# Local attention on eight cores: the first head's probabilities turned at a step's head, one operation for both heads' maxima and reciprocals, one Ln and Exp for both norms

## The chip, the cores and the metric

The kernel runs on the eight cores of one Trainium2 chip, one program on all of them. Each core has five engines that work in parallel and meet at semaphores: TensorE (PE, matrix products; PEld are its weight loads), VectorE (DVE), ScalarE (ACT), GpSimd (POOL) and SyncE (SP), which issues transfers. The metric is the device time in microseconds (us) of the slowest core; lower is better.

## The reference

Two layers are computed on 2048 tokens of 128 channels: a state-space layer with a gated output, a mixture of experts, a causal attention, and last a stack of six blocks of local attention and feed-forward. Only the local attention is touched. Cut to what matters:

```
for i in range(6):                                   # DEPTH
    x = attn_layer(shift_tokens(x), Wqkv[i], ...) + x
    x = ffn_layer(shift_tokens(x), ...) + x

def attn_layer(x, Wqkv, qs, ksc, Wo):                # 16 heads of 64
    q, k, v = split(x @ Wqkv)
    q = l2norm(q) * qs;  k = l2norm(k) * ksc         # t / max(norm, 1e-12)
    q = q * cos * scale + rotate_half(q) * sin * scale
    k = k * cos * inv   + rotate_half(k) * sin * inv
    # 32-token windows; a query sees its own window and the one before
    p = softmax(where(mask, -max, q k^T * 8.0))
    return (p v) @ Wo
```

## The kernel before

The last six blocks run one after the other; each core keeps a window of 512 tokens (its own 256 and a shrinking halo), channels on the partitions. Block l (here "layer l", 0 to 5) is one call of `windowed_attention` and one of `feed_forward`. Queries go in chunks: layers 0 and 1 have 8 chunks (4 "pairs"), layers 2 to 5 have 6 chunks (3 pairs). The softmax of one head covers 4 groups of 86 or 82 columns, or 3 groups of 92 to 75.

`windowed_attention` is a software pipeline written out by hand. A unit is two heads; there are 8 units (0 to 7) in a layer, and steps t = -4 to 8. In step t every engine works on several units, in the order of its own loop. The numbers in brackets are lines of the kernel before:

- PE (1119): `project(t+4)` (products of q and k, 1025), `project_values` (two of the 12 or 16 value products, 1037; they are all made by step 1 or 3), `turn(t, 0)` (transposes of the first head's probabilities, 1087), `score(t+2)` (mask 1067, scores 1073), `attend(t)` (1102), `turn(t, 1)`, `norms_k(t+4)` (1045), `project_out` (1113, from step 4), `norms_q(t+4)` (1054).
- ACT (1197): `copy_out(t-1)` (1193), `square(t+4)` (1154), value copies (1145), `invert_k(t+3)` (Ln and Exp over all keys, 1162, 1164), `invert_q(t+3)` (the same on 6 or 8 columns, 1172, 1174), `exponentials(t+2)` for both heads (1184; each group also reads its sum).
- DVE (1285): `invert_sums(t+1)` for each head (1274), `multiply(t+4)` (four products with the rotary tables, 1236), value copy (1221), `copy_turned(t, 0)` (1282), `maximum(t+2)` for each head (1261 and `neg_max` 1265), `finish_keys(t+3)` (`k_rot`, 1245), `scale_queries(t+3)` (`q_scale`, 1254), `copy_turned(t, 1)`.
- POOL (1328): `normalise(t+1, 0)` (1321), `add_products(t+3)` (`k_sum` 1313, `q_rot` 1315, after the transfers of `swapped`), `normalise(t+1, 1)`, and in steps 0 to 3 of layers 0 to 4 `scale_table` (938).
- SP: the four transfers of `swapped` for a unit once its four products are there.

Transposes use one PSUM bank, `t_ps`, which the even value products use too; `o_ps` serves the odd value products and `attend`. The scores of the two heads stand in two neighbouring banks, `s_ps`. Before a transpose PE waits for the values of the step:

```
pe.wait_ge(sem.normalised, 2 * n + part + 1)
wait(pe, sem.turned_copied, 2 * n + part)
pe.wait_ge(sem.v_copied[0], values_by(u))
```

Of the kernel before, what the change touches and what calls it, by code (L numbers as in the profile page):

```python
# [953 lines left out]
def windowed_attention(nc, r, sem, l):  # L954
# [8 lines left out]
    s_ps, t_ps, o_ps = r.banks[4:6], r.banks[6], r.banks[7]  # L963
    VS = 2 * lay.chunks
# [31 lines left out]
    with nc.Block() as block:  # L996
# [21 lines left out]
        def _(pe):  # L1018
            def project(u, which):
                n = unit(u)  # L1020
                for i in which:
                    bank, x0, semaphore = ((k_banks[n % 2], k0, sem.k_logged), (q_banks[n % 2], s0, sem.q_logged))[i]

                    wait(pe, semaphore, n - 1)
                    pe.matmul(bank[:, 0:WIN - x0], r.w_qk[s][:, i, u * P:(u + 1) * P], r.ys[:, x0:WIN], start=True, stop=True  # L1025
                              ).then_inc(sem.projected, 1)

            def project_values(j):
# [5 lines left out]
                if u > 0:  # L1034
                    pe.wait_ge(*((sem.turned_copied, 2 * unit(u)), (sem.out_copied, slot(u)))[j % 2])
# [11 lines left out]
            def norms_q(u):  # L1047
# [4 lines left out]
                for c in range(lay.chunks):  # L1052
                    jj, odd = c // 2, c % 2
                    mm = pe.matmul(q_banks[n % 2][64 * odd:64 * odd + 64, jj:jj + lay.pairs + 1:lay.pairs], r.sq_q[:, n % 2, s0 + c * qc:s0 + c * qc + 64],
# [25 lines left out]
            def turn(u, part):  # L1080
# [4 lines left out]
                pe.wait_ge(sem.v_copied[0], values_by(u))  # L1085
# [33 lines left out]
            for t in STEPS:  # L1119
                if there(t + 4):  # L1120
# [3 lines left out]
                if there(t):  # L1124
                    turn(t, 0)
# [13 lines left out]
        def _(act):  # L1139
# [16 lines left out]
            def invert_k(u):  # L1156
# [5 lines left out]
                act.activation(r.inv_k[:, k0:WIN], k_banks[n % 2][:, 0:nk], ACT.Ln, bias=r.tiny[:, 0:1], scale=float(2 ** 20)).then_inc(sem.k_logged, 1)  # L1162
                act.wait_ge(sem.k_logged, n + 1)
                act.activation(r.inv_k[:, k0:WIN], r.inv_k[:, k0:WIN], ACT.Exp, bias=r.half_shift[:, 0:1], scale=-0.5).then_inc(sem.k_inverted, 1)

            def invert_q(u):
                n = unit(u)
                cols = slice(0, lay.chunks)
                act.wait_ge(sem.q_norm_made, n + 1)

                wait(act, sem.q_scaled, n - 1)
                act.activation(r.inv_q[:, n % 2, cols], q_banks[n % 2][:, cols], ACT.Ln, bias=r.tiny[:, 0:1], scale=float(2 ** 20)).then_inc(sem.q_logged, 1)
                act.wait_ge(sem.q_logged, n + 1)
                act.activation(r.inv_q[:, n % 2, cols], r.inv_q[:, n % 2, cols], ACT.Exp, bias=r.half_shift[:, 0:1], scale=-0.5
                               ).then_inc(sem.q_inverted, 1)
# [20 lines left out]
            for t in STEPS:  # L1196
# [18 lines left out]
        def _(dve):  # L1215
# [754 lines left out]
```

## Time and profile before

| | |
|---|---|
| median of three executions | 1087.39 us (1083.45 to 1112.76) |
| profiled execution | 1088.87 us |
| its span, slowest core (core 1) | 1087.1 us; the other cores 1064.4 to 1082.7 us |
| mean granted PE clock of core 1 | 0.829 of full speed; other cores 0.835 to 0.857 |
| busy: PE, DVE, ACT, POOL | 811.0, 698.6, 535.6, 258.2 us (75, 64, 49, 24 %) |
| first attention unit to last of the six layers | 552.8 to about 1071 us of the span |

The page of the profile is of core 1. Busy shares are of the whole span; the six attention blocks fill only part of its second half. A granted clock of 1.00 is 2.4 GHz, 0.50 is 1.2 GHz, and a value between is a mean over a stretch. In timeline rows the first number is the start, the second the duration in us; a duration contains some overlap with the next row of the same engine, so lengths of a chain are best taken as differences of starts. In brackets stands how long the engine was idle ahead of the row, and what released it.

### The profile page before, as it was taken

How to read it: one execution, taken by the hardware profiler on the slowest of the kernel's cores; microseconds unless marked ns; L12 is line 12 of the kernel's file. 1: busy time of each engine (PE TensorE's matmuls, PEld its weight loads, DVE VectorE, ACT ScalarE, POOL GpSimd, SP SyncE). 2: the span in 40 equal slices, each digit the busy share in tenths (PEclk: the TensorE clock that was granted, in tenths of full speed). 3: DMA queues.
4: the chain of work that ended last, by engine and by line, in shares of the span. 5: the costliest groups of instructions: out<-in, count | busy, mean ns of one | idle time of the engine just before them, and what ended most of it. 6: DMA issues, size and time to landing. Idle time of an engine off the chain costs nothing. (4 is left out here: it accounts for less than half of the span.)

```text
span 1087.1 us, 17815 instructions; the slowest of 8 cores (1064.4 to 1087.1 us)
## 1 busy us (share of the span) xinstructions
PE 811.0 (75%) x6075; PEld 423.8 (39%) x6075; DVE 698.6 (64%) x1676; ACT 535.6 (49%) x1511; POOL 258.2 (24%) x294
## 2 busy tenths in 40 slices
PE   2500541696774899999978979998987887887886
PEld 1200530132410223223234554565555455555565
DVE  4599569778476778785057746654674664664674
ACT  2400220455400355556748836763773664674683
POOL 1900009300010000000016503530460351261240
PEclk9855676587655799999979997886888988988998
DMA  4000000400355000000034105200620620420220
GB/s 133 1 0 0 1 1 0 138 1 1 98 64 57 1 1 2 1 1 1 2 94 109 37 1 144 70 18 10 157 52 1 146 62 2 129 66 4 46 46 5
DMA packets 31581, 46.26 MB, mean 43 GB/s; under 512 B 6610, under 2 KB 26995, under 8 KB 30596
## 3 DMA queue, kind: packets, MB, share of 16 engines
q1 hardware_dynamic: 29460, 44.07, 17.1%
q10 hardware_dynamic: 1968, 1.05, 0.4%
q8 instruction: 49, 0.80, 0.3%
q14 instruction: 40, 0.33, 0.1%
q0 software_dynamic: 64, 0.01, 0.0%
HBM read 24.31 MB, written 2.10 MB: 24 GB/s over the span
## 5 line engine op out<-in xcount | busy, mean ns | idle before, releaser
L817 DVE TENSOR_REDUCE part_max<-psum 128x1 f32<-128x512 f32 (+3 forms) x256 | 147.2, 633 | 48.9 <-PE psum L714 41.8
L810 ACT ACTIVATE weights<-psum 128x936 f32<-128x936 f32 (+3 forms) x128 | 110.8, 884 | 130.2 <-PE psum L736 116.3
L1184 ACT ACTIVATE probs<-psum,neg_max,q_scale 128x86 f32<-128x86 f32 (+5 forms) x320 | 129.7, 422 | 45.6 <-DVE neg_max L1265 45.5
L714 PE MATMUL psum<-k_all,q_all 96*128 96x512 bf16 (+3 forms) x256 | 103.4, 427 | 35.9 <-DMA q_all<-query_parts 12.3
L1236 DVE TENSOR_TENSOR products<-psum,tabs 128x464 f32<-128x464 f32 (+5 forms) x192 | 89.5, 525 | 53.0 <-ACT sq_k L1154 43.1
L1025 PE MATMUL psum<-ys,w_qk 128*128 128x464 f32 (+5 forms) x192 | 82.1, 556 | 11.1 <-PEq L1349 8.6
L1321 POOL TENSOR_TENSOR probs<-probs,inv_sums 128x344 f32<-128x344 f32 (+5 forms) x96 | 63.7, 665 | 106.5 <-DVE inv_sums L1274 77.0
L1325 POOL MEMSET products<- 128x64 f32 x6 | 0.9, 152 | 366.3 <-POOLq L1806 249.4
L1037 PE MATMUL psum<-w_v,ys 128*86 128x512 f32 (+5 forms) x160 | 85.4, 661 | 0.0
L736 PE MATMUL psum<-q_all,k_all 99*128 99x468 bf16 (+3 forms) x256 | 82.4, 353 | 1.2 <-ACT weights L810 0.9
L714 PEld LDWEIGHTS psum<-k_all,q_all 96*128 96x128 bf16 x256 | 25.5, 101 | 129.9 <-DVE part_max L817 99.5
L1102 PE MATMUL psum<-turned_sb,v_win 86*64 86x54 f32 (+5 forms) x1280 | 55.5, 231 | 27.6 <-DVE turned_sb L1282 26.9
L1282 DVE COPY turned_sb<-psum 86x512 f32<-86x512 f32 (+5 forms) x96 | 56.9, 592 | 28.2 <-PE psum L1087 28.0
L1313 POOL TENSOR_TENSOR k_sum<-products,swapped 128x464 f32<-128x464 f32 (+5 forms) x48 | 47.2, 984 | 105.4 <-DMA swapped<-products 84.5
L472 PE MATMUL psum<-wexp,hT 128*128 128x512 f32 x64 | 47.8, 837 | 32.2 <-ACT scaled_exp L536 32.2
L1184 ACT ACTIVATION_READ_ACCUMULATOR probs<-psum,neg_max,q_scale 128x1 f32 x320 | 65.7, 205 | 0.0
L260 PE MATMUL psum<-bcT,y_osc 128*128 128x128 f32 x32 | 7.4, 317 | 77.0 <-DVE y_osc L363 77.0
L1087 PE MATMUL psum<-ident,probs 128*86 128x128 f32 (+5 forms) x320 | 56.6, 294 | 10.8 <-ACT v_win L1145 5.9
L1102 PEld LDWEIGHTS psum<-turned_sb,v_win 86*64 86x64 f32 (+5 forms) x1280 | 49.2, 142 | 38.7 <-DVE turned_sb L1282 36.9
L536 ACT ACTIVATE scaled_exp<-psum,select 128x128 f32<-128x128 f32 x128 | 34.7, 383 | 53.7 <-DVE select L507 40.5
L938 POOL TENSOR_SCALAR tabs<-base_tab,qk_scale 128x512 f32<-128x512 f32 x24 | 37.5, 1565 | 97.8 <-POOLq L560 97.8
L754 PE MATMUL psum<-weights,v_flat 128*32 128x468 f32 (+3 forms) x512 | 59.4, 537 | 0.0
(238 smaller groups left out, 1609.7 us busy)
## 6 DMA issues: line engine op xcount, KB each, us to landing
w_qk<-in_w_qk SPq DMA_DIRECT2D x6, 1024.0 KB
swapped<-products SPq DMA_DIRECT2D x32, 116.0 KB, 2.3
swapped<-products SPq DMA_DIRECT2D x32, 108.0 KB, 2.3
swapped<-products SPq DMA_DIRECT2D x32, 98.0 KB, 2.3
w_v<-in_w_v SPq DMA_DIRECT2D x6, 512.0 KB
wo<-in_w_out SPq DMA_DIRECT2D x6, 512.0 KB
swapped<-products SPq DMA_DIRECT2D x32, 90.5 KB, 2.2
swapped<-products SPq DMA_DIRECT2D x32, 81.5 KB, 2.2
```

Of the source, the lines that this page charges most:

```text
L714: mm = pe.matmul(bank[:, 0:keys], r.q_all[0:MAX_ROW, h, qt * P:(qt + 1) * P], r.k_all[0:MAX_ROW, h, kb * BT:kb * BT + keys], start=True, s ...
L736: mm = pe.matmul(bank[:, q0:BT], r.k_all[:, head, kt * P:(kt + 1) * P], r.q_all[:, head, q0:BT], start=True, stop=not diag, skip_group_che ...
L754: mm = pe.matmul(acc[32 * a:32 * a + V_COLS, q0:BT], r.v_flat[:, v0:v0 + V_COLS], r.weights[:, (2 * j + a // 2) % 4, a % 2, q0:BT], start= ...
L810: act.activation(r.weights[:, i % 4, :, q0:BT], r.pairs[i % 2][:, :, q0:BT], ACT.Exp).then_inc(sem.exp_done, 1)
L817: dve.tensor_reduce(r.part_max[:, a, qt, kb:kb + 1], max_bank(m, i)[1][:, 0:max_keys(qt, kb)], AX.X, ALU.max).then_inc(sem.part_max_done, 1)
L1025: pe.matmul(bank[:, 0:WIN - x0], r.w_qk[s][:, i, u * P:(u + 1) * P], r.ys[:, x0:WIN], start=True, stop=True).then_inc(sem.projected, 1)
L1037: pe.matmul(v_bank(j)[0:kc, :], r.ys[:, first:first + kc], r.w_v[s][:, half * BT:(half + 1) * BT], start=True, stop=True).then_inc(sem.v_m ...
L1102: mm = pe.matmul(o_ps[64 * part:64 * part + 64, c * qc:(c + 1) * qc], r.v_win[0:kc, c, head * DH:(head + 1) * DH], r.turned_sb[0:kc, part, ...
L1184: e = act.activation(r.probs[:, n % 3, part, g * kc:(g + 1) * kc], s_ps[part][:, g * kc:(g + 1) * kc], ACT.Exp, bias=r.neg_max[:, n % 2, i ...
L1236: dve.tensor_tensor(r.products[:, n % 2, j, x0:WIN], bank[:, 0:WIN - x0], r.tabs[:, s, j, x0:WIN], ALU.mult).then_inc(sem.multiplied, 1)
L1282: dve.tensor_copy(r.turned_sb[0:kc, part, 0:cols], t_ps[0:kc, 0:cols]).then_inc(sem.turned_copied, 1)
L1321: pool.tensor_tensor(probs, probs, r.inv_sums[:, n % 2, of_head(part)].unsqueeze(2).to_broadcast([P, lay.pairs, kc]), ALU.mult).then_inc(s ...
```

## The change

- `turn(t, 0)` on PE and `copy_turned(t, 0)` on DVE become the first thing of a step. The transposes of the first head then wait for the values of the step before (`values_by(u - 1 + part)`), and the even value product waits for the new copy.
- `maximum` for each head becomes `maxima`: one reduction over both banks, one `neg_max`; all exponentials of a unit wait for it. `invert_sums` becomes one reciprocal for both heads, after all exponentials of the unit, and both `normalise` wait for it.
- The squared sums of the queries go into columns behind those of the keys in the same bank, and one Ln and one Exp cover both (`invert_norms`). The q bank is free once its squares and products are made.

```
@@ tensor @@
             for t in STEPS:
+                if there(t):
+                    turn(t, 0)
                 if there(t + 4):
                     project(t + 4, range(2))
                 for j in values_in(t):
                     project_values(j)
-                if there(t):
-                    turn(t, 0)
                 if there(t + 2):
                     score(t + 2)
...
-                if u > 0:
-                    pe.wait_ge(*((sem.turned_copied, 2 * unit(u)), (sem.out_copied, slot(u)))[j % 2])
+                if u >= 0 and j % 2 == 0:
+                    pe.wait_ge(sem.turned_copied, 2 * unit(u) + 1)
+                if u > 0 and j % 2 == 1:
+                    pe.wait_ge(sem.out_copied, slot(u))
...
-                pe.wait_ge(sem.v_copied[0], values_by(u))
+                pe.wait_ge(sem.v_copied[0], values_by(u - 1 + part))
@@ scalar @@
+            def invert_norms(u):
                 n = unit(u)
                 act.wait_ge(sem.k_norm_made, n + 1)
+                act.wait_ge(sem.q_norm_made, n + 1)
                 wait(act, sem.k_final, n)
+                wait(act, sem.q_scaled, n)
+                cols = slice(0, nk + lay.chunks)
+                act.activation(r.inv[:, cols], k_banks[n % 2][:, cols], ACT.Ln, bias=r.tiny[:, 0:1], scale=float(2 ** 20)).then_inc(sem.norms_logged, 1)
+                act.wait_ge(sem.norms_logged, n + 1)
+                act.activation(r.inv[:, cols], r.inv[:, cols], ACT.Exp, bias=r.half_shift[:, 0:1], scale=-0.5).then_inc(sem.norms_inverted, 1)
...
-                act.wait_ge(sem.neg_max_ready, 2 * n + part + 1)
+                act.wait_ge(sem.neg_max_ready, n + 1)
@@ vector @@
-            def maximum(u, part):
+            def maxima(u):
                 n = unit(u)
+                dve.wait_ge(sem.scored, 2 * n + 2)
+                dve.tensor_reduce(r.row_max[:, n % 2, heads].rearrange("p (a g) -> p a g", a=2),
+                                  r.scores[:, :, 0:lay.cols].rearrange("p a (g k) -> p a g k", k=kc), AX.X, ALU.max).then_inc(sem.max_ready, 1)
...
-            def invert_sums(u, part):
+            def invert_sums(u):
                 n = unit(u)
+                dve.wait_ge(sem.exponentiated, 2 * n + 2)
+
+                wait(dve, sem.normalised, 2 * (n - 1))
+                dve.reciprocal(r.inv_sums[:, n % 2, heads], r.sums[:, n % 2, heads]).then_inc(sem.sums_inverted, 1)
...
             for t in STEPS:
+                if there(t):
+                    copy_turned(t, 0)
                 if there(t + 1):
-                    invert_sums(t + 1, 0)
-                    invert_sums(t + 1, 1)
+                    invert_sums(t + 1)
...
                 copy_values(values_in(t))
-                if there(t):
-                    copy_turned(t, 0)
                 if there(t + 2):
-                    maximum(t + 2, 0)
-                    maximum(t + 2, 1)
+                    maxima(t + 2)
@@ gpsimd @@
             def normalise(u, part):
                 n = unit(u)
-                pool.wait_ge(sem.sums_inverted, 2 * n + part + 1)
+                pool.wait_ge(sem.sums_inverted, n + 1)
```

The order on DVE in a middle step of layer 0 (reciprocals of unit t+1 to the second turned copy), before:

```order
L1274 RECIPROCAL inv_sums<-sums 128x4 x2
L1236 TENSOR_TENSOR products<-psum,tabs 128x464 x2
L1236 TENSOR_TENSOR products<-psum,tabs 128x432 x2
L1221 COPY v_win<-psum 86x512
L1282 COPY turned_sb<-psum 86x512
L1261 TENSOR_REDUCE row_max<-psum 128x4
L1265 SCALAR_TENSOR_TENSOR neg_max<-row_max,q_scale 128x4
L1261 TENSOR_REDUCE row_max<-psum 128x4
L1265 SCALAR_TENSOR_TENSOR neg_max<-row_max,q_scale 128x4
L1245 SCALAR_TENSOR_TENSOR k_rot<-inv_k,k_sum 128x464
L1254 TENSOR_SCALAR q_scale<-inv_q 128x8
L1282 COPY turned_sb<-psum 86x512
```

The same place of the changed kernel, where the first row holds the second copy of step t-1 and the first copy of step t:

```order
L1279 COPY turned_sb<-psum 86x512 x2
L1271 RECIPROCAL inv_sums<-sums 128x8
L1235 TENSOR_TENSOR products<-psum,tabs 128x464 x2
L1235 TENSOR_TENSOR products<-psum,tabs 128x432 x2
L1220 COPY v_win<-psum 86x512
L1259 TENSOR_REDUCE row_max<-psum 128x8
L1263 SCALAR_TENSOR_TENSOR neg_max<-row_max,q_scale 128x8
L1244 SCALAR_TENSOR_TENSOR k_rot<-inv,k_sum 128x464
L1253 TENSOR_SCALAR q_scale<-inv 128x8
```

The first turned copy has left the place between the value copy and the maxima, and stands ahead of the reciprocal, whose two instructions are one. On PE, one middle step of layer 0 before, from the projections of unit t+4:

```order
L1025 MATMUL psum<-ys,w_qk 128x464
L1025 MATMUL psum<-ys,w_qk 128x432
L1037 MATMUL psum<-w_v,ys 86x512 x2
L1087 MATMUL psum<-ident,probs 86x128 x4
L1067 MATMUL psum<-mask_bf,ident_bf 128x344 x2
L1073 MATMUL psum<-k_rot,q_rot 54x86 x16
L1102 MATMUL psum<-turned_sb,v_win 64x54 x16
L1087 MATMUL psum<-ident,probs 86x128 x4
L1045 MATMUL psum<-sq_k,ones_head 128x464
L1054 MATMUL psum<-pair_sum,sq_q 64x2 x8
```

And in the changed kernel:

```order
L1095 MATMUL psum<-ident,probs 86x128 x4
L1031 MATMUL psum<-ys,w_qk 128x464
L1031 MATMUL psum<-ys,w_qk 128x432
L1045 MATMUL psum<-w_v,ys 86x512 x2
L1075 MATMUL psum<-mask_bf,ident_bf 128x344 x2
L1081 MATMUL psum<-k_rot,q_rot 54x86 x16
L1110 MATMUL psum<-turned_sb,v_win 64x54 x16
L1095 MATMUL psum<-ident,probs 86x128 x4
L1053 MATMUL psum<-sq_k,ones_head 128x464
L1062 MATMUL psum<-pair_sum,sq_q 64x2 x8
```

The first four transposes now stand ahead of the projections and values; nothing is added or taken away on PE.

## Rows read from the trace of the kernel before

**Rows 1.** Page, part 5: line, engine, operation | busy, mean ns | idle before, releaser.
```profile
L1184 ACT ACTIVATE probs<-psum,neg_max,q_scale 128x86 f32<-128x86 f32 (+5 forms) x320 | 129.7, 422 | 45.6 <-DVE neg_max L1265 45.5
L1087 PE MATMUL psum<-ident,probs 128*86 128x128 f32 (+5 forms) x320 | 56.6, 294 | 10.8 <-ACT v_win L1145 5.9
L1102 PE MATMUL psum<-turned_sb,v_win 86*64 86x54 f32 (+5 forms) x1280 | 55.5, 231 | 27.6 <-DVE turned_sb L1282 26.9
```
**Rows 2.** Busy time by stretch: length, PE, PEld, DVE, ACT, POOL, PE clock, DMA, GB/s.
```profile
603.42:611.79 8.37, 8.03 (x108) 4.76 (x105) 6.14 (x16) 7.01 (x24) 5.25 (x5) 1.00 0.25 59
674.00:711.80 37.80, 37.23 (x409) 21.88 (x407) 26.31 (x66) 28.59 (x99) 22.91 (x23) 0.81 0.29 70
799.71:806.77 7.06, 6.05 (x84) 4.06 (x81) 4.82 (x15) 5.44 (x20) 4.52 (x5) 0.83 0.24 57
870.00:881.90 11.90, 11.76 (x85) 6.88 (x86) 5.75 (x18) 5.85 (x20) 5.29 (x6) 0.59 0.30 72
888.09:894.36 6.27, 4.97 (x81) 3.57 (x78) 4.53 (x15) 5.29 (x19) 3.71 (x5) 1.00 0.26 62
```
**Rows 3.** Timeline, ACT, one step of layer 0: start, duration, instruction, idle before.
```profile
603.42 0.42 ACT L1184 ACTIVATE probs<-psum,neg_max,q_scale 128x86 f32<-128x86 f32 x1 [0.94 <-DVE neg_max L1265]
...
606.64 0.54 ACT L1193 COPY attn<-psum 128x432 f32<-128x432 f32 x1
607.04 0.60 ACT L1154 ACTIVATE sq_k<-psum 128x464 f32<-128x464 f32 x1
...
610.55 0.30 ACT L1174 ACTIVATE inv_q<-inv_q,half_shift 128x8 f32<-128x8 f32 x1
611.79 0.42 ACT L1184 ACTIVATE probs<-psum,neg_max,q_scale 128x86 f32<-128x86 f32 x1 [0.94 <-DVE neg_max L1265]
```
**Rows 4.** Timeline, DVE, the same step.
```profile
607.73 2.21 DVE L1236 TENSOR_TENSOR products<-psum,tabs 128x464 f32<-128x464 f32 x4 [0.75 <-ACT sq_k L1154]
609.86 0.68 DVE L1221 COPY v_win<-psum 86x512 f32<-86x512 f32 x1
610.46 0.68 DVE L1282 COPY turned_sb<-psum 86x512 f32<-86x512 f32 x1
611.06 0.50 DVE L1261 TENSOR_REDUCE row_max<-psum 128x4 f32<-128x344 f32 x1
```
**Rows 5.** Timeline, DVE, layer 3, step 3.
```profile
893.25 0.55 DVE L1282 COPY turned_sb<-psum 87x384 f32<-87x384 f32 x1
893.72 0.41 DVE L1261 TENSOR_REDUCE row_max<-psum 128x3 f32<-128x261 f32 x1
894.17 0.16 DVE L1265 SCALAR_TENSOR_TENSOR neg_max<-row_max,q_scale 128x3 f32<-128x3 f32 x1
```
**Rows 6.** Timeline, POOL and DVE, where their work overlaps (layers 0, 0, 3, 3).
```profile
570.21 1.16 POOL L1313 TENSOR_TENSOR k_sum<-products,swapped 128x464 f32<-128x464 f32 x1 [5.52 <-DMA swapped<-products]
570.49 0.90 DVE L1265 SCALAR_TENSOR_TENSOR neg_max<-row_max,q_scale 128x4 f32<-128x4 f32 x1
869.24 1.56 POOL L938 TENSOR_SCALAR tabs<-base_tab,qk_scale 128x512 f32<-128x512 f32 x1
870.10 0.16 DVE L1265 SCALAR_TENSOR_TENSOR neg_max<-row_max,q_scale 128x3 f32<-128x3 f32 x1
```
**Rows 7.** Timeline, PE waits in step 0 of layers 0 and 1; DVE in layer 3.
```profile
583.58 0.61 PE L1087 MATMUL psum<-ident,probs 128*86 128x128 f32 x4 [1.86 <-ACT v_win L1145]
683.63 0.55 PE L1102 MATMUL psum<-turned_sb,v_win 82*64 82x50 f32 x5 [0.57 <-DVE turned_sb L1282]
859.62 1.14 DVE L1245 SCALAR_TENSOR_TENSOR k_rot<-inv_k,k_sum 128x362 f32<-128x362 f32 x1 [2.78 <-POOL k_sum L1313]
```
**Rows 8.** Timeline, ACT, DVE and PE in step 6 of layer 3.
```profile
905.34 0.46 ACT L1193 COPY attn<-psum 128x330 f32<-128x330 f32 x1
905.60 0.54 DVE L1282 COPY turned_sb<-psum 87x384 f32<-87x384 f32 x1
906.24 0.91 PE L1102 MATMUL psum<-turned_sb,v_win 87*64 87x55 f32 x24 [1.25 <-DVE turned_sb L1282]
```

More of the change, by code:

```diff
@@ L963, in windowed_attention @@
     s_ps, t_ps, o_ps = r.banks[4:6], r.banks[6], r.banks[7]
+    heads, norms = slice(0, lay.chunks), slice(nk, nk + lay.chunks)
     VS = 2 * lay.chunks
@@ L1021, in project @@
                 for i in which:
-                    bank, x0, semaphore = ((k_banks[n % 2], k0, sem.k_logged), (q_banks[n % 2], s0, sem.q_logged))[i]
-                    wait(pe, semaphore, n - 1)
+                    bank, x0 = ((k_banks[n % 2], k0), (q_banks[n % 2], s0))[i]
+                    if i == 0:
+                        wait(pe, sem.norms_logged, n - 1)
+                    else:
+                        wait(pe, sem.squared, 2 * (n - 2) + 2)
+                        wait(pe, sem.multiplied, 4 * (n - 2) + 4)
                     pe.matmul(bank[:, 0:WIN - x0], r.w_qk[s][:, i, u * P:(u + 1) * P], r.ys[:, x0:WIN], start=True, stop=True
@@ L1053, in norms_q @@
                     jj, odd = c // 2, c % 2
-                    mm = pe.matmul(q_banks[n % 2][64 * odd:64 * odd + 64, jj:jj + lay.pairs + 1:lay.pairs], r.sq_q[:, n % 2, s0 + c * qc:s0 + c * qc + 64],
+                    mm = pe.matmul(k_banks[n % 2][64 * odd:64 * odd + 64, nk + jj:nk + jj + lay.pairs + 1:lay.pairs], r.sq_q[:, n % 2, s0 + c * qc:s0 + c * qc + 64],
                                    r.pair_sum[:, :], start=True, stop=True, skip_group_check=True)
@@ L1110, in project_out @@
                     if j == OUT_ORDER[0]:
-                        pe.wait_ge(sem.k_logged, unit(UNITS - 1))
+                        pe.wait_ge(sem.norms_logged, unit(UNITS - 1))
                     mm = pe.matmul(k_banks[0][:, 0:nq], r.wo[s][:, j, :], r.attn[:, j, 0:nq], start=j == OUT_ORDER[0], stop=j == OUT_ORDER[-1],
@@ L1154, in square @@
                     act.activation(to[:, n % 2, x0:WIN], bank[:, 0:WIN - x0], ACT.Square).then_inc(sem.squared, 1)
-            def invert_k(u):
+            def invert_norms(u):
                 n = unit(u)
                 act.wait_ge(sem.k_norm_made, n + 1)
+                act.wait_ge(sem.q_norm_made, n + 1)
                 wait(act, sem.k_final, n)
[L1162 to L1175, printed above, removed]
+                wait(act, sem.q_scaled, n)
[3 more added lines that the diff above has]
+                act.activation(r.inv[:, cols], r.inv[:, cols], ACT.Exp, bias=r.half_shift[:, 0:1], scale=-0.5).then_inc(sem.norms_inverted, 1)
             def exponentials(u, part):
                 n = unit(u)
-                act.wait_ge(sem.neg_max_ready, 2 * n + part + 1)
+                act.wait_ge(sem.neg_max_ready, n + 1)
                 wait(act, sem.turned, 2 * (n - 3) + part + 1)
@@ L1204, in _ @@
                 if there(t + 3):
-                    invert_k(t + 3)
-                    invert_q(t + 3)
+                    invert_norms(t + 3)
                 if t < 0:
@@ L1240, in finish_keys @@
                 n = unit(u)
-                dve.wait_ge(sem.k_inverted, n + 1)
+                dve.wait_ge(sem.norms_inverted, n + 1)
                 dve.wait_ge(sem.summed, 2 * n + 1)
                 wait(dve, sem.scored, 2 * (n - 1))
-                dve.scalar_tensor_tensor(r.k_rot[:, n % 2, k0:WIN], r.inv_k[:, k0:WIN], 1e12, r.k_sum[:, k0:WIN], ALU.min, ALU.mult
+                dve.scalar_tensor_tensor(r.k_rot[:, n % 2, k0:WIN], r.inv[:, 0:nk], 1e12, r.k_sum[:, k0:WIN], ALU.min, ALU.mult
                                          ).then_inc(sem.k_final, 1)
@@ L1651, in program @@
         r.pairs = [psum[:, 0:2, :], psum[:, 2:4, :]]
+        r.scores = psum[:, 4:6, :]
         r.d = ins
@@ L1825, in program @@
                     r.sq_k = sb(f"sq_k{l}", [P, 2, WIN], within=a)
-                    r.inv_k = sb(f"inv_k{l}", [P, WIN], within=a)
-                    r.inv_q = sb(f"inv_q{l}", [P, 2, 8], within=a)
+                    r.inv = sb(f"inv{l}", [P, WIN], within=a)
                     r.q_scale = sb(f"q_scale{l}", [P, 2, 8], within=a)
```

22 lines of the change are left out of this document (6 added, 16 removed).

## The prediction, on record before the changed kernel ran

> **What bounds the kernel now.** I read the page's list of costly groups first, for who waits in the attention blocks. ScalarE's exponentials are led by 45.6 us of idle time, nearly all until VectorE's `neg_max`; PE's `attend` products by 27.6 us, 26.9 of it until `turned_sb`; PE's transposes by 5.9 us until the value copy [rows 1]. So the three engines wait for one another, and the question is which loop closes the step. The windows tell this per stretch. In a middle step of layer 0 (8.37 us, clock 1.00) PE is busy 8.03, ACT 7.01, DVE 6.14 us; in layer 1 at clock 0.81 PE is busy 37.23 of 37.80 us; in layer 3, step 3, with no value products left, it is busy 4.97 of 6.27 us [rows 2].
>
> The timelines then show the loop at full clock. ScalarE's exponentials run from 603.42 to 606.64 (3.22 us), `copy_out` 0.40, the square of k from 607.04; DVE's products start at 607.73 (0.69 later), the value copy at 609.86 (2.13), the turned copy at 610.46 (0.60), the reduction at 611.06 (0.60), and the next exponentials at 611.79 (0.73) [rows 3, 4]. The sum is 3.22 + 0.40 + 0.69 + 2.13 + 0.60 + 0.60 + 0.73 = 8.37 us, the whole step, with no gap. PE, though busiest, has 0.34 us to spare. Where the clock is low PE closes the step instead.
>
> **The change part by part.** Sums are made against the profiled execution (1088.87 us, span 1087.1); the median of the runs is 1.5 us lower.
>
> *(1) Turned copy out of the loop, joint reduction in.* The copy of the first head leaves the chain: 0.60 us with four pairs, 893.72 - 893.25 = 0.47 with three [rows 4, 5]. At a step's head it lies beside DVE's wait for the exponentials and for the square (the 0.75 us in front of the products alone [rows 4]); without that cover it would cost the same 0.47 to 0.60 again. The joint reduction is in no row. A reduction of 344 elements takes 0.50, one of 261 takes 0.41 [rows 4, 5]: 0.09/83 = 1.08 ns an element. So 688 elements take 0.50 + 344 x 0.00108 = 0.87, and 522 take 0.69 us. The first `neg_max` comes later by 0.37 or 0.28 us. Bounds: not below the time of the 344 or 261 elements alone (0 extra), not above two whole reductions (+0.50, +0.41). I take the slope. Net for steps 0 to 3 where this loop closes the step: 0.37 - 0.60 = -0.23 and 0.28 - 0.47 = -0.19. With layer 0 (4 steps), layers 3 and 4 (3 each, step 1 runs at a low clock) and layer 5 (4): -0.92 - 1.9 = -2.8 us.
>
> *(2) Steps -2 and -1.* There is no turned copy yet to remove, and the reduction is longer all the same. Twelve such steps; two (step -1 of layers 3 and 4) hide it behind a late `k_sum`, as `k_rot` waited 2.78 us for it [rows 7], and one (step -2 of layer 0) behind a `neg_max` held until GpSimd is through [rows 6]. Left: 3 x 0.37 + 6 x 0.28 = +2.8 us.
>
> *(3) Steps 4 and 5.* Here units follow each other through the scores: mask products wait for the last exponentials. Step 5 pays the reduction: 2 x 0.37 + 4 x 0.28 = +1.9 us. In step 4 ScalarE was the late one; without `invert_q` (its Exp is 0.30 us [rows 3], the Ln taken as the same, so some 0.6) it is early, and `neg_max` decides. But GpSimd now starts its normalising only after all exponentials of a unit, some 1.6 us (half of 3.22) later, so `k_sum` or `q_rot` runs when `neg_max` wants to start. Price between -0.2 (ScalarE's lead, less the reduction) and +1.0 (a whole `k_sum`, 1.16); I take +0.4, nearest to half an operation. Six layers: +2.4 us.
>
> *(4) Step 6.* Today the turned copy stands behind the last reciprocal and starts at 905.60, ending 906.14; `attend` starts at 906.24. It also needs `copy_out`, which ends at 905.80 [rows 8]. With the copy early, `copy_out` is next: 0.34 us saved, some 0.4 with four pairs; six layers -2.4 us. All that comes behind moves with it.
>
> *(5) Stretches where PE closes the step.* No PE instruction is added or removed, so only its waits can go. In step 0 the transposes waited 1.86 us for a value copy that ScalarE makes after its squares [rows 7]; the new wait asks for the step before's. This is 5.9 us in four waits [rows 1], about 1.35 each in the other three layers that have it. In layer 0 it gives nothing, as the loop of (1) is next. In layers 3 and 4 a low clock follows at once (11.76 of 11.90 us busy at 0.59 [rows 2]), so PE's earlier start is kept: about -1.5 us each. In layers 1 and 2 the 0.57 us wait of `attend` [rows 7] goes: -0.6 each. In layer 2, steps 2 and 3, 1.01 of 7.06 us is PE idle at clock 0.83 [rows 2]; the loop of (1) there is near the 6.27 us of layer 3, so -0.8 and, with a shorter step before it, -0.5. Sum: -3.0 - 1.2 - 1.3 = -5.5 us. The new order has its own wait: the transposes at the head need the second turned copy, queued on DVE behind maxima, `k_rot` and `q_scale`. I estimate that copy some 2.4 us behind the start of the reduction, and PE at least 2.9 us of work behind the scores in layer 0; it fits.
>
> *(6) GpSimd in the short steps.* In layers 2 to 5 the normalising of the second head ends about when `neg_max` starts. I take four collisions of 0.4: +1.6 us, between 0 and 16 x 0.7.
>
> *(7) Nothing.* Fewer reciprocals and `neg_max` (0.16 us each [rows 5]) stand behind the first `neg_max` or in DVE's idle time; the joint Ln and Exp wait for the query norms, which PE makes a step ahead; the other `normalise` waits are for the next step's transposes, now 1.8 us nearer but still most of a step away.
>
> Sum: -2.8 + 2.8 + 1.9 + 2.4 - 2.4 - 5.5 + 1.6 = -2.0 us, or 1086.9 us against the profiled execution and 1085.4 against the median.
>
> **A rule weighed.** A `neg_max` that started while `k_sum` ran took 0.90 us and ended with it, where it takes 0.16 alone; but one that ran within a `scale_table` operation (869.24 for 1.56 us) took 0.16 [rows 5, 6]. The Trainium skill says (GPSIMD Engine Reference, section 8, Key points) that GpSimd shares its SBUF interfaces with VectorE and contends with VectorE instructions that have two SBUF inputs; `neg_max` has two. By that sentence every GpSimd operation would hold it; the trace agrees for `k_sum` and not for `scale_table`.
>
> **The rivals.**
> - *R1, GpSimd's later work holds `neg_max` in most steps: slower.* For it: the 0.90 us row, and that GpSimd's chain starts 1.6 us later in every step. Against it: in layer 0 POOL is busy only 5.25 of 8.37 us, 1.57 of them the harmless table operation. Price: about 0.5 us (half of 1.16, less the gap) in each of up to 44 steps; the sum above has 10 such events. It turns to slower than before at some 14. With 30, +10 us more: 1095 to 1097; with `scale_table` holding it too (20 steps), about the same again, 1100 as the far end.
> - *R2, PE's waits are worth what they show: faster.* All 26.9 + 5.9 us of [rows 1] go, and a PE that idles less in steps 0 and 1 keeps its full clock in layers 3 and 4: an 11.9 us stretch at 0.59 would take about 7 to 8, -4 each. Against: the loop through ScalarE and DVE, gapless, lets go of 0.2 us a step. A half of it: 1072 to 1078.
> - *R3, the clock.* It differs among cores by 0.829 to 0.857 with the same program; steps of another shape may lose it in one more place, as layer 3 did: +4 us, 1090.
> - *R4, the joint reduction costs two whole ones, plus a fixed part for the second bank.* +0.13 x 44 = +6 us: 1091.
>
> **How the numbers follow.** Chances: the forecast (1078 to 1089) 0.5; R1 0.2; R2 0.17; R3 and R4 0.13. The range takes R2 down to 1071 and R1 up to 1098, and leaves out the far ends. About 2% (21.7 us) is what a measurement of this kernel can tell from no change. Faster by that means below 1065.6, only R2 in full: 0.03. Slower means above 1109.1: R1 at its far end together with R3, 0.03. Within: 0.94.
>
> **What would show it.** In the changed profile: layer 0's middle steps at 8.1 to 8.2 us; the joint reduction 0.87 and 0.69 us; no wait for `v_win` ahead of the transposes and little for `turned_sb` ahead of `attend` in steps 0 to 3; PE waiting instead at the head, or for products ahead of the norms; `neg_max` over 0.16 us in about ten units, most in step 4; two short ScalarE instructions fewer per unit. Wrong if the reduction is not on the slope, if many `neg_max` are held, or if low-clock stretches come or go.

## The result, and the profile after

The changed kernel is slower: 1095.54 us median (1091.01 to 1124.77, 20 runs) against 1087.82 us (1079.63 to 1112.76, 20 runs); the ratio to before is 1.0077, interval 1.0053 to 1.0101. That is some 8 us more, where 2 us less was forecast. Some executions of either kernel run with the cores of one die at a lower granted clock and take some per cent longer; ratios and their intervals leave these out, medians do not. The profiled execution of the changed kernel took 1094.16 us, span 1092.4 us on core 2.

The page, part 5, of the changed kernel, for the groups of [rows 1] and the two that wait most anew:

```profile
L1184 ACT ACTIVATE probs<-psum,neg_max,q_scale 128x86 f32<-128x86 f32 (+5 forms) x320 | 130.7, 425 | 68.5 <-DVE neg_max L1263 68.5
L1279 DVE COPY turned_sb<-psum 86x512 f32<-86x512 f32 (+5 forms) x96 | 57.2, 596 | 71.1 <-PE psum L1095 70.6
L1316 POOL TENSOR_TENSOR probs<-probs,inv_sums 128x344 f32<-128x344 f32 (+5 forms) x96 | 64.3, 675 | 133.9 <-DVE inv_sums L1271 128.1
L1110 PE MATMUL psum<-turned_sb,v_win 86*64 86x54 f32 (+5 forms) x1280 | 56.4, 233 | 27.6 <-DVE v_win L1220 13.3
L1095 PE MATMUL psum<-ident,probs 128*86 128x128 f32 (+5 forms) x320 | 59.4, 304 | 12.2 <-issue 6.5
```

The wait of the transposes for `v_win` is gone, as the edit says. But `attend` is idle 27.6 us as before ([rows 1]). 13.3 us of it are now a wait for the odd value copy, which frees the bank that it writes; before, 26.9 us were for `turned_sb`. ScalarE's idle time until `neg_max` rose from 45.5 to 68.5 us, part of it the 0.6 us a unit that its shorter work leaves.

The middle step of layer 0 does what was worked out. ScalarE and DVE of the changed kernel, timeline, one step (compare [rows 3, 4]):

```profile
606.38 0.43 ACT L1184 ACTIVATE probs<-psum,neg_max,q_scale 128x86 f32<-128x86 f32 x1 [1.20 <-DVE neg_max L1263]
...
614.53 0.43 ACT L1184 ACTIVATE probs<-psum,neg_max,q_scale 128x86 f32<-128x86 f32 x1 [1.21 <-DVE neg_max L1263]
```

```profile
612.84 0.68 DVE L1220 COPY v_win<-psum 86x512 f32<-86x512 f32 x1
613.44 0.86 DVE L1259 TENSOR_REDUCE row_max<-psum 128x8 f32<-128x688 f32 x1
614.33 0.17 DVE L1263 SCALAR_TENSOR_TENSOR neg_max<-row_max,q_scale 128x8 f32<-128x8 f32 x1
```

The step is 614.53 - 606.38 = 8.15 us (8.37 before, 8.14 by the sum), and the joint reduction takes 0.86 us (0.87 by the slope). So the loss lies elsewhere. The table gives the length of each step, the time from the first exponential of a unit to that of the next, as the median of the eight cores of one profiled execution. The last column has what the prediction's terms come to:

| step (layers) | before | changed | what the terms said of the difference |
|---|---|---|---|
| -1 (0, 1, 5) | 7.35, 7.15, 5.49 | 7.72, 7.49, 5.73 | +0.37, +0.37, +0.28 |
| 0 (0, 1, 3, 5) | 7.95, 7.75, 6.42, 5.96 | 8.04, 7.83, 6.51, 5.73 | -0.23 in 0, -0.6 in 1, -0.19 in 5 |
| 1 (0, 1, 2, 3, 4) | 8.35, 8.12, 8.32, 6.99, 9.92 | 11.10, 11.62, 6.91, 9.92, 6.41 | -0.23 in 0; -1.5 each in 3 and 4, step 0 included |
| 2 (0, 3, 5) | 8.37, 6.23, 5.63 | 8.13, 6.02, 5.42 | -0.23, -0.19, -0.19 |
| 4 + 5 (0 to 5) | 11.04, 10.77, 8.80, 8.56, 8.57, 8.28 | 11.50, 11.21, 9.84, 9.55, 9.98, 10.57 | +0.7 each |

Three things stand out: step 1 lost about 3 us in layers 0, 1 and 3 (and won 3.5 in layer 4 and 1.4 in layer 2); step 0 gained nothing except in layer 5; steps 4 and 5 cost 6.6 us in sum instead of 4.3. The windows of the changed kernel (columns as in [rows 2]): step 1 of layer 0 on core 0 and on core 2, and step 1 of layer 1 on core 2:

```profile
582.34:594.74 12.40, 12.40 (x109) 7.40 (x109) 6.41 (x13) 6.65 (x22) 6.03 (x6) 0.66 0.23 57
590.02:598.16 8.14, 7.53 (x98) 4.47 (x98) 5.89 (x13) 6.46 (x23) 5.27 (x6) 1.00 0.29 70
687.72:700.17 12.45, 12.45 (x108) 7.26 (x107) 6.23 (x13) 6.52 (x22) 5.83 (x6) 0.63 0.27 62
```

The same step of layer 0 takes 8.14 us at clock 1.00 and 12.40 at 0.66, and at the low clock PE has no idle time in it. Ahead of each of the three PE pauses once, in step 0 (its timeline on core 0, core 2, core 2):

```profile
581.14 1.93 PE L1110 MATMUL psum<-turned_sb,v_win 86*64 86x54 f32 x16 [2.37 <-DVE v_win L1220]
588.83 1.11 PE L1110 MATMUL psum<-turned_sb,v_win 86*64 86x54 f32 x16 [2.37 <-DVE v_win L1220]
686.54 1.75 PE L1110 MATMUL psum<-turned_sb,v_win 82*64 82x50 f32 x16 [2.25 <-DVE v_win L1220]
```

So the pause does not decide alone: in layer 0, behind one pause of 1.98 to 2.38 us, six cores lose clock (11.1 to 12.5 us) and two keep it (8.1); in layer 1, behind 2.25 us, all eight lose some (9.2 to 12.5). In the kernel before PE waited longer in sum, but in two parts: in layer 0 five cores wait 1.86 and 0.90 us and take 8.34 us in step 1. The other three, whose first wait was 1.92, 2.42 or 2.75 us, take 12.3 to 12.4.

Steps 4 and 5 of the short layers have a low clock too. Both steps of layer 3: before on core 2, changed on core 1 and on core 2:

```profile
876.65:885.22 8.57, 8.00 (x146) 5.83 (x141) 6.42 (x21) 7.13 (x30) 5.38 (x7) 1.00 0.20 45
890.23:899.46 9.23, 6.95 (x129) 5.25 (x130) 6.74 (x14) 6.80 (x28) 6.24 (x7) 1.00 0.18 43
892.98:904.10 11.12, 9.15 (x117) 7.03 (x118) 6.35 (x14) 6.85 (x29) 6.94 (x8) 0.69 0.13 30
```

At full clock the two steps lost 0.66 us, near what was forecast; at 0.69 they lost 2.55. Of the 32 pairs of these steps (layers 2 to 5, eight cores) 2 are under clock 0.9 before and 20 in the changed kernel. In layers 0 and 1, at 1.00, they lost 0.46 and 0.44 us.

And the reason why step 0 gained nothing in layers 0 to 4: GpSimd and DVE of the changed kernel, timeline, in steps 0 and 1 of layer 0 and step 3 of layer 3 (line 938 is `scale_table`):

```profile
588.55 0.75 POOL L1316 TENSOR_TENSOR probs<-probs,inv_sums 128x344 f32<-128x344 f32 x1
589.29 1.56 POOL L938 TENSOR_SCALAR tabs<-base_tab,qk_scale 128x512 f32<-128x512 f32 x1
...
597.37 1.55 POOL L938 TENSOR_SCALAR tabs<-base_tab,qk_scale 128x512 f32<-128x512 f32 x1
...
891.14 0.95 POOL L1308 TENSOR_TENSOR k_sum<-products,swapped 128x362 f32<-128x362 f32 x1 [1.37 <-DVE products L1235]
892.04 0.88 POOL L1310 TENSOR_TENSOR q_rot<-products,swapped 128x330 f32<-128x330 f32 x1
```

```profile
589.49 0.50 DVE L1263 SCALAR_TENSOR_TENSOR neg_max<-row_max,q_scale 128x8 f32<-128x8 f32 x1
...
597.96 0.17 DVE L1263 SCALAR_TENSOR_TENSOR neg_max<-row_max,q_scale 128x8 f32<-128x8 f32 x1
...
892.08 0.87 DVE L1263 SCALAR_TENSOR_TENSOR neg_max<-row_max,q_scale 128x6 f32<-128x6 f32 x1
```

The last `neg_max` ends with `q_rot`, as in [rows 6]. The first starts 0.20 us after a `scale_table` operation and is 0.33 us longer than the second, which starts 0.59 us after one. This is regular: on the eight cores 39 `neg_max` start 0.16 to 0.33 us after the start of a `scale_table`, and each ends 0.69 to 0.72 us after it; none that starts 0.57 us or more after it is longer than 0.17 us. Six that start within 0.04 us of one are not held (0.20 us at most). So `scale_table` does hold it, but not beyond 0.7 us after its own start, and the row of 0.16 us in [rows 6] started 0.86 us into one. Layer 5 has no `scale_table` in step 0, and there the step gained its 0.23 us. In the kernel before no `neg_max` of steps 0 and 5 was over 0.25 us on any core; in the changed one (six layers, eight cores) 38 of 48 are in step 0 and 27 of 48 in step 5. In all 16 of the 48 of a core are held, 4.9 us in sum (means of the eight cores); before it were 15 of 96 with 5.2 us, in other steps.

### The profile page after: what moved, and what is told of

Same layout as the page of the kernel before. It is cut to its first block and busy times, and to the rows that moved or that the text cites. A ratio compares the mean times of both kernels' runs of the same rounds, so it can differ in the third digit from the quotient of the medians.

```text
span 1092.4 us, 17535 instructions; the slowest of 8 cores (1072.8 to 1092.4 us)
## 1 busy us (share of the span) xinstructions
PE 804.8 (74%) x6075; PEld 423.7 (39%) x6075; DVE 694.2 (64%) x1532; ACT 516.6 (47%) x1415; POOL 258.8 (24%) x294
## 3 DMA queue, kind: packets, MB, share of 16 engines
q10 hardware_dynamic: 1968, 1.05, 0.5%
## 5 line engine op out<-in xcount | busy, mean ns | idle before, releaser
L1184 ACT ACTIVATE probs<-psum,neg_max,q_scale 128x86 f32<-128x86 f32 (+5 forms) x320 | 130.7, 425 | 68.5 <-DVE neg_max L1263 68.5
L1031 PE MATMUL psum<-ys,w_qk 128*128 128x464 f32 (+5 forms) x192 | 76.6, 525 | 11.6 <-PEq L1344 9.1
L1045 PE MATMUL psum<-w_v,ys 128*86 128x512 f32 (+5 forms) x160 | 80.3, 626 | 1.7 <-DVE turned_sb L1279 1.6
L1110 PE MATMUL psum<-turned_sb,v_win 86*64 86x54 f32 (+5 forms) x1280 | 56.4, 233 | 27.6 <-DVE v_win L1220 13.3
L472 PE MATMUL psum<-wexp,hT 128*128 128x512 f32 x64 | 43.2, 763 | 34.3 <-ACT scaled_exp L536 34.3
L1095 PE MATMUL psum<-ident,probs 128*86 128x128 f32 (+5 forms) x320 | 59.4, 304 | 12.2 <-issue 6.5
```

Of the source, the lines that this page charges most:

```text
L1045: pe.matmul(v_bank(j)[0:kc, :], r.ys[:, first:first + kc], r.w_v[s][:, half * BT:(half + 1) * BT], start=True, stop=True).then_inc(sem.v_m ...
L1095: mm = pe.transpose(t_ps[0:kc, g * P:(g + 1) * P], r.probs[:, n % 3, part, g * kc:(g + 1) * kc], r.ident[:, :])
L1110: mm = pe.matmul(o_ps[64 * part:64 * part + 64, c * qc:(c + 1) * qc], r.v_win[0:kc, c, head * DH:(head + 1) * DH], r.turned_sb[0:kc, part, ...
L1184: e = act.activation(r.probs[:, n % 3, part, g * kc:(g + 1) * kc], s_ps[part][:, g * kc:(g + 1) * kc], ACT.Exp, bias=r.neg_max[:, n % 2, i ...
```

## Experiments: the four parts alone

Two theories. A: the moved order helps, the joined operations cost. B: the order itself costs, through new waits and the clock. The four edits were applied to the kernel before, one at a time.

**The order alone.**

```
+                if there(t): turn(t, 0)            # PE, head of the step
...
+                if there(t): copy_turned(t, 0)     # DVE, head of the step
```

> The kernel before with one edit alone: the first transposes and their copy at a step's head (with the two waits that belong to it); maxima, reciprocals and norms stay as before. Theory A (the order helps, the joined operations cost): the loop through ScalarE and DVE loses the copy, 0.60 or 0.47 us in each of steps 0 to 3, in 14 steps about 7 us, and PE's waits in step 0 and layer 2 go, some 4 us more; faster by 5 to 11 us, ratio 0.990 to 0.995. Theory B (the order itself costs, because PE waits at the head or a low clock follows in steps 0 and 1): ratio 1.000 to 1.006.

Measured: 1081.93 us median, ratio 0.9942 (0.9916 to 0.9969). Faster, at the small end. Step 0 is 7.35 us in layer 0 (-0.60, the whole copy), but a middle step of layer 3 only 6.10 instead of 5.76, and steps 4 and 5 became longer by 5 us over the six layers; 20 of the 32 pairs of the short layers are under clock 0.9, as many as in the changed kernel. Step 1 grew to 9.93 us in layer 0 and 11.14 in layer 1, behind pauses of PE of 1.9 and 1.8 us. So theory B's low clock is there as well, and the order wins in spite of it. In the timeline of this run, DVE and PE in step 3 of layer 3:

```profile
884.06 0.52 DVE L1247 SCALAR_TENSOR_TENSOR k_rot<-inv_k,k_sum 128x362 f32<-128x362 f32 x1
884.50 0.52 DVE L1256 TENSOR_SCALAR q_scale<-inv_q 128x6 f32<-128x6 f32 x1
884.57 0.54 DVE L1284 COPY turned_sb<-psum 87x384 f32<-87x384 f32 x1
...
887.02 1.79 DVE L1238 TENSOR_TENSOR products<-psum,tabs 128x362 f32<-128x362 f32 x4 [0.53 <-PE psum L1025]
```

```profile
885.22 0.53 PE L1089 MATMUL psum<-ident,probs 128*87 128x128 f32 x3 [1.08 <-issue]
```

PE idles 1.08 us at the head, and starts 0.11 us after the second turned copy has ended; DVE's products in turn wait 0.53 us for PE. This wait took part of the place of the one removed. In step 5 of layer 0 the reciprocals stand behind the turned copy, so GpSimd normalises both heads back to back:

```profile
628.49 0.69 DVE L1284 COPY turned_sb<-psum 86x512 f32<-86x512 f32 x1 [0.75 <-PE psum L1089]
629.10 0.23 DVE L1276 RECIPROCAL inv_sums<-sums 128x4 f32<-128x4 f32 x2
```

**The maxima alone.**

```
-                    maximum(t + 2, 0)
-                    maximum(t + 2, 1)
+                    maxima(t + 2)
```

> The kernel before with one edit alone: one reduction over both banks and one neg_max for both heads, for which all exponentials wait. Theory A: the copy stays in the loop, so the longer reduction costs 0.37 or 0.28 us in each of 48 units less those where PE closes the step, about 36 of them: 10 to 15 us slower, ratio 1.009 to 1.014. Theory B (the joined maxima are hidden and GpSimd's later start is the cost): within 4 us, ratio 0.998 to 1.004.

Measured: 1109.9 us median, ratio 1.0212 (1.0159 to 1.0265). Theory A, and more than it said. A middle step of layer 0 is 8.74 us (+0.37, as priced), of layer 3 6.43. What goes beyond the price stands mostly in step 1: 12.60 us at clock 0.65 in layer 1 and 8.63 at 0.84 in layer 3, which the expectation did not have. This part loses most. Only 7 of the 48 `neg_max` of a core are held in it, so holds are not its cost.

**The reciprocals alone.**

```
-                    invert_sums(t + 1, 0)
-                    invert_sums(t + 1, 1)
+                    invert_sums(t + 1)
```

> The kernel before with one edit alone: one reciprocal for both heads, behind all exponentials, for which both normalisations wait. Theory A: GpSimd's work starts 1.2 to 1.6 us later in every step; it costs only in steps 4 to 6, where k_sum and q_rot then meet neg_max and the transposes of the next unit wait: 0.4 to 0.8 us a layer, 3 to 5 us, ratio 1.003 to 1.005. Theory B (GpSimd's later start is most of the loss): 8 us or more, ratio over 1.007. In the trace neg_max over 0.3 us in more units than before.

Measured: 1087.1 us median, ratio 1.0015 (0.9983 to 1.0047): no difference that can be told; the 3 to 5 us of theory A stay possible, theory B's 8 us do not. The held `neg_max` rose from 15 to 29 of 96 a core, from 5.2 to 9.2 us in sum, as both theories said, and the time did not follow: most holds cost nothing.

**The norms alone.**

```
-                    invert_k(t + 3)
-                    invert_q(t + 3)
+                    invert_norms(t + 3)
```

> The kernel before with one edit alone: one Ln and one Exp for the norms of keys and queries. Both theories: ScalarE is rarely the last, only in step 4, so 0 to 3 us faster, ratio 0.997 to 1.000; if the Ln waits for the query norms somewhere it would show as a wait ahead of it and a ratio over 1.000.

Measured: 1085.9 us median, ratio 0.9998 (0.9965 to 1.0031). Nothing, though ScalarE does 96 instructions less.

## Experiments: the losses of the changed kernel, one by one

All four are edits of the changed kernel, or start from it.

**Maxima separate again** (order, reciprocals and norms stay).

```
-                    maxima(t + 2)
+                    maximum(t + 2, 0)
+                    maximum(t + 2, 1)
```

> The changed kernel with the maxima undone: two reductions and two neg_max again; first transposes and copy at the step's head, joint reciprocals and joint norms stay. Theory A (the joint maxima are what makes the change slower, mostly in steps -1 to 1): 8 to 13 us faster than the changed kernel, ratio to before 0.994 to 0.999. Theory B (the three joins share the loss about evenly): ratio 1.001 to 1.005.

Measured: 1082.2 us median, ratio 0.9943 (0.9902 to 0.9984). The joint maxima are the whole of the loss: without them the change is as good as the order alone. Here 42 of 96 `neg_max` a core are held, 12.6 us in sum, more than in the changed kernel. What the joint maxima add to this version stands, summed over the layers, in step 1 (5.8 us, low clock), in step 0 (3.2), in steps 4 and 5 (2.2) and in step -1 (1.2). They also lengthen PE's single wait ahead of `attend` in step 0, from 1.90 to 2.37 us in layer 0, 1.80 to 2.25 in layer 1 and 1.12 to 1.66 in layer 3 (medians of the cores). Their price on top of the new order is 1.0077 - 0.9943 = 1.3 %, against 2.1 % without it, since in steps 2 and 3 of the new order another wait closes the step anyway (8.11 with the order alone, 8.13 with all).

**Maxima written to PSUM.**

```
+            def row_max(n, cols):
+                first = 400 + 16 * (n % 2)
+                return s_ps[0][:, first + cols.start:first + cols.stop]
```

> The changed kernel with one edit: the joint reduction writes its maxima into spare columns of a score bank in PSUM, so neg_max reads one operand from PSUM and one from SBUF. Theory A (GpSimd's tensor_tensor holds neg_max because both read SBUF): no neg_max over 0.3 us in the trace, step 0 of layer 0 at 7.7 instead of 8.04 us, steps 4 and 5 shorter by 0.2 to 0.5 us a layer, 2 to 4 us in all, ratio to before 1.003 to 1.006. Theory B (the hold costs nothing, something else is later anyway): ratio unchanged at 1.007 to 1.009. Theory C (neg_max is held whatever it reads): durations of 0.5 to 0.9 us stay.

Measured: 1087.26 us median, ratio 1.0005 (0.9974 to 1.0037). The rows of the tile, all 48 of a core (ns minimum/median/maximum):

```profile
L1267 DVE SCALAR_TENSOR_TENSOR neg_max<-psum,q_scale x48: 164/165/168, 576.9 to 1057.7; 128x6 f32<-128x6 f32 x32, 128x8 f32<-128x8 f32 x16
```

In the changed kernel the same row reads:

```profile
L1263 DVE SCALAR_TENSOR_TENSOR neg_max<-row_max,q_scale x48: 165/168/870, 574.0 to 1065.9; 128x6 f32<-128x6 f32 x32, 128x8 f32<-128x8 f32 x16
```

Not one is held any more, on any of the eight cores, though GpSimd's work is the same. On the core with these rows, step 0 of layer 0, timeline of GpSimd and of DVE:

```profile
592.15 1.56 POOL L938 TENSOR_SCALAR tabs<-base_tab,qk_scale 128x512 f32<-128x512 f32 x1
```

```profile
592.37 0.17 DVE L1267 SCALAR_TENSOR_TENSOR neg_max<-psum,q_scale 128x8 f32<-128x8 f32 x1
```

The start is again 0.22 us after that of `scale_table`, and now the duration is 0.17 instead of 0.50. Step 0 of layers 0, 1 and 3 falls to 7.73, 7.50 and 6.24 us, which is what the sum had (7.95 - 0.23 = 7.72). The ratio is better than theory A's 1.003 to 1.006, and not by its terms. Steps 4 and 5 together are only 0.3 us shorter over the six layers, where it had 0.2 to 0.5 us a layer: there the holds cost next to nothing. Step 0 gives 1.5 us in sum, and the largest share is step 1, which lost its clock less deeply (9.76 and 9.55 us in layers 0 and 1 at the median). PE's pause ahead of it is the same 2.37 and 2.25 us, so why the clock fell less is not shown.

**The pause split**: in step 0 the key norms come ahead of `attend`.

```
+                if t == 0:
+                    norms_k(t + 4)
                 if t >= 0:
                     attend(t)
```

> The changed kernel with one edit: in step 0 alone PE makes the key norms of unit 4 ahead of attend instead of behind it, which splits its pause of 2.37 us (waiting for the odd value copy) in two. Theory A (the long pause is what costs the clock in step 1 of layers 0, 1 and 3): step 1 of layers 0 and 1 at 8.1 to 8.5 us on most cores instead of 11, 4 to 8 us faster than the changed kernel, ratio to before 1.000 to 1.004. Theory B (the clock falls for another reason): step 1 stays near 11 us, ratio 1.007 to 1.009.

Measured: 1093.07 us median, ratio 1.0037 (0.9999 to 1.0075). PE's one wait of 2.37 us becomes 0.75 and 0.60. Step 1 is 8.11, 7.88 and 6.54 us in layers 0, 1 and 3 (11.10, 11.62 and 9.92 in the changed kernel), theory A. The window of step 1 of layer 1, core 0:

```profile
679.87:687.73 7.86, 6.62 (x95) 4.12 (x95) 5.74 (x13) 6.15 (x22) 5.04 (x6) 1.00 0.29 70
```

The ratio's interval overlaps that of the changed kernel, and not all is won: three cores still show 10.1 us there, three of layer 0 9.06, and in layer 2 step -1 grew from 7.18 to 7.91 us. The low clock is partly moved rather than removed: in steps 4 and 5 of the short layers it is there in 25 of 32 pairs. That the shape of PE's waiting in step 0 sets the clock of step 1 is shown for most cores in these three places; a rule for where it falls is not.

**Both mends.** The edits of the last two together.

> The changed kernel with both mends at once: maxima written to PSUM (no hold of neg_max) and the key norms ahead of attend in step 0 (split pause). Theory A (hold and clock are separate losses, 0.7 and 0.4 % of the time, and add): ratio to before 0.994 to 0.999. Theory B (they are one loss seen twice): 0.9995 to 1.003.

Measured: 1084.43 us median, ratio 0.9965 (0.9929 to 1.0002). That fits two losses which add (0.7 and 0.4 % off 1.0077 make 0.9966), theory A. The interval just touches theory B's 0.9995, and as part of what the first mend gave was clock in step 1, they are not wholly apart.

## Experiments: a better order

**A tuned version**: the moved transposes and the joint norms, maxima and reciprocals separate, and on DVE (in short):

```
                 if there(t + 1): invert_sums(t + 1, 0)
                 if there(t):     copy_turned(t, 0)
                 if there(t + 1): invert_sums(t + 1, 1)
...
                 if there(t):     copy_turned(t, 1)
                 if there(t + 3): finish_keys(t + 3); scale_queries(t + 3)
```

> A version meant to be better than both: first transposes at the step's head and joint norms as in the changed kernel, but separate maxima and reciprocals; on DVE the first reciprocal stands ahead of the first turned copy, and the second turned copy ahead of k_rot and q_scale. Theory A (in the order alone, steps 4 and 5 are long because the reciprocals wait behind the turned copy, and the middle steps of layers 2 to 5 because PE's head waits for the second copy behind k_rot): middle steps of layer 3 at 5.6 to 5.8 us instead of 6.1, steps 4 and 5 back within 0.3 us of before; ratio to before 0.985 to 0.991. Theory B: no better than the order alone, 0.993 to 0.996.

Measured: 1071.54 us median of six executions, ratio 0.9853 (0.9797 to 0.9908), better than both kernels. Step 5 of layers 0 and 1 is 5.27 and 5.19 us (5.94 and 5.75 with the order alone), and step 1 keeps its clock: 8.14 and 7.93 us. The middle steps of layer 3 are 5.96 and 6.00, not 5.6 to 5.8, and steps 4 and 5 are not back within 0.3 us of before outside layers 0 and 1: 10.9 us in layer 3 (8.56) and 9.8 in layer 5 (8.28), with 21 of the 32 pairs at a low clock. These parts of the expectation missed.

**The first reciprocal ahead of the copy**, with the order alone:

> The order alone (as in the first experiment), but on DVE the first head's reciprocal stands ahead of the first turned copy. Theory A (steps 4 and 5 grew by 5 us over the six layers because the reciprocals, and so GpSimd, wait behind the turned copy): step 5 of layers 0 and 1 at 5.2 instead of 5.9 and 5.8 us, 2 to 4 us faster than the order alone, ratio to before 0.990 to 0.993. Theory B: no difference, 0.994.

Measured: 1080.06 us median, ratio 0.9895 (0.986 to 0.9929). Step 5 of layers 0 and 1 is 5.25 and 5.19 us, as theory A said. But steps 4 and 5 over the six layers are not shorter than with the order alone (62.4 against 61.2 us; 56.0 before): in layers 2 to 5 the low clock stays, in 25 of 32 pairs. The larger gain is one that the theory did not have: step 1 keeps its clock, 8.14 and 7.93 us in layers 0 and 1 instead of 9.93 and 11.14, which is 5 us, as much as the ratio gained. In step 0 of layer 0 PE waits 1.23 us ahead of `attend` and 1.05 us or more ahead of the value products, instead of 1.90 and 0.39. The intervals of the two orders overlap a little (0.9929 and 0.9916).

**The second copy ahead of `k_rot`**, with the order alone:

> The order alone, but on DVE the second turned copy stands ahead of k_rot and q_scale. Theory A (PE's head waits 1.1 us for that copy in the middle steps of layers 2 to 5, which closes the step): steps 2 and 3 of layers 3 to 5 shorter by 0.1 to 0.4 us, 2 to 4 us faster than the order alone, ratio to before 0.990 to 0.993. Theory B (ScalarE's square and DVE's products close it anyway): 0.994.

Measured: 1083.04 us median, ratio 0.9952 (0.9921 to 0.9982). Steps 2 and 3 of layer 3 stay at 6.10 and 6.12 us. Theory B: PE's wait at the head of step 3 shrinks from 1.09 to 0.57 us, and the step does not. Which wait takes its place was not tried.

**The tuned version with the pause split.**

> The tuned version of the second set (transposes at the head, joint norms, separate maxima and reciprocals, reciprocal and second copy ahead) with the key norms ahead of attend in step 0. Theory A (its clock in step 1 is kept already, step 1 at 8.14, 7.93 and 6.82 us): nothing more, ratio 0.983 to 0.988. Theory B (some cores still lose the clock there): 0.980 to 0.983.

Measured: 1082.67 us median, ratio 0.9889 (0.9846 to 0.9932). No better than without; the intervals overlap, also with that of the first reciprocal ahead alone (0.9895). So what of the tuned version, beyond the order and that reciprocal, gains anything is not shown.

## Why the prediction was wrong

The sign was wrong, by its own steps as follows.

- **(1), held in steps 2 and 3, missed in step 0.** The loop, the removed 0.60 and 0.47 us and the slope of the reduction measured 8.13 to 8.15 us against 8.14, 6.02 against 6.04. The table has -0.24, -0.21, -0.21. Step 0 of layer 0 was to give -0.23, and +0.09 was measured: `neg_max` now falls into the first part of a `scale_table` there. The PSUM experiment gives back exactly this. In layer 5, without a `scale_table`, step 0 gave -0.23 (forecast -0.19).
- **(2) held** where it can be read: +0.37, +0.34, +0.24 us in step -1 of layers 0, 1 and 5.
- **(3) was near in size at full clock and left out the clock.** On cores at 1.00, steps 4 and 5 lost 0.46 us in layer 0, 0.44 in layer 1, 1.0 in layer 2 and 0.66 in layer 3, against some 0.7 a layer. The 6.6 us of the table instead of 4.3 come with the low clock of layers 2 to 5, and this comes with the moved order: 17 to 25 of 32 pairs are under 0.9 in each of the ten kernels that have it, 2 to 7 in the four that have not. No term had it, and no run shows why.
- **(3) and (6), the holds, are not what these steps lost.** The two terms had 10 held `neg_max` of 0.4 us; 16 of a core were held, 4.9 us in sum, but 15 with 5.2 us had been before. With none held, steps 4 and 5 were 0.3 us shorter in all. The sentence on the page GPSIMD Engine Reference (the Trainium skill, section 8, Key points) is borne out for its condition, two SBUF inputs: with them `neg_max` takes up to 1.01 us in the changed kernel (0.87 on core 2), with one of them in PSUM never over 0.168. The prediction took `scale_table` for harmless from one row; it holds `neg_max` as well, up to 0.7 us after its start: the variant of R1 that it had put at its far end. Here it cost step 0 its gain, 1.5 us in sum, and not the 10 us of R1.
- Not seen at all was that the reciprocals, standing behind the turned copy, wait in step 5 for PE's transposes: 0.67 and 0.56 us in layers 0 and 1 with the order alone.
- **(4) in part**: the last step shortened by 0.2 to 0.6 us in five layers; in layer 4 it is 2.0 us longer, with five cores at a clock of 0.68 to 0.70. Its sum has a slip: 4 x 0.34 + 2 x 0.4 is 2.2 us, not 2.4.
- **(5) failed, and decides the sign.** It said -5.5 us, "so PE's earlier start is kept". PE did start its transposes early, but `attend` then waited 2.37 us in one piece for the odd value copy, where before PE had waited 1.86 and 0.90 us apart. This wait, for the bank and not for data, was not in the list of what comes next. Behind the pause the clock was low in step 1 of layers 0, 1 and 3 on most cores (+2.8, +3.5, +2.9 us), and no longer in layer 4 (-3.5). Steps 0 to 3 of layers 1 to 4 came out some 1.5 us longer in sum instead of 5.5 shorter, and step 1 of layer 0 adds the 2.8 us. The split pause brings step 1 back to 8.11, 7.88 and 6.54 us. R3 had the mechanism with a chance for one more place; it happened in three, and in steps 4 and 5. The term for layer 1 was also read off a core that was unlike the others: core 1 had the single wait of 0.57 us of [rows 7] at a low clock, while six of the eight cores waited 1.86 and 0.84 us there, as in layer 0, with their steps at full clock.
- **(7) held** for the norms (0.9998) and, within what can be told, for the reciprocals.
- The range's high end, 1098, holds the median; the direction was wrong. That the time lies where R1 put it, 1095 to 1097, is luck: its mechanism, many holds that each cost half a microsecond, is not what made up the time. R3's mechanism, at more places than it had, is the largest part. Which part of the kernel to take back is shown: without the joint maxima the loss is gone, although a low clock remains in step 1 of layer 1 (11.11 us) and in steps 4 and 5.

## What to carry to other kernels

Joining two small operations makes the first consumer wait for the sum of both; where that consumer closes the loop, the saved instruction overhead does not pay. When work is moved to a step's head, list for each instruction behind it the next wait, for the banks it writes too, and look at what now stands behind the moved one on its own queue: here one reciprocal put back ahead of it went with 0.9895 instead of 0.9942. And the shape of PE's idle time matters as well as its amount: 2.76 us in two parts mostly kept the clock, 2.37 in one mostly did not. Read the granted clock of a step on every core before its length is put down to a wait.

## What the runs showed of the hardware that was not expected

- A DVE operation on 6 or 8 elements with two operands in SBUF took up to 1.01 us while GpSimd worked through a `tensor_tensor`, and 0.38 to 0.54 us where it began 0.16 to 0.33 us after the start of GpSimd's `tensor_scalar` of 1.56 us, ending 0.7 us after that start; it took 0.17 where it began 0.57 us or more behind that start, and 0.168 us at most in all 48 cases of each core once one of its operands stood in PSUM.
- Behind a single pause of PE of 1.98 to 2.38 us, with PE otherwise busy, a step of 8.1 us at clock 1.00 took 9.2 to 12.5 us at clocks down to 0.63 in 14 of 16 cases (eight cores, layers 0 and 1 of the changed kernel). With the pause cut into 0.75 and 0.60 us, 10 of 16 kept 1.00.
- With the first transposes at a step's head, 17 to 25 of 32 cases (eight cores, layers 2 to 5) had a granted clock under 0.9 in steps 4 and 5, mostly 0.66 to 0.83; in the kernels without it 2 to 7 had. The cause is open.
